# Two attention layers on one core: row maxima applied head by head, low parts on VectorE, merged value matmuls summed by GpSimd, masks made on chip, first image loaded in halves

### Which function is being tuned?

```python
# layer 0: group norm (8 groups), 4 heads of 16, output projection, residual on the normalized x
xn = group_norm(x)
q, k, v = split(xn @ w_qkv)                       # per head
res = softmax(q @ k.T * 64**-0.5) @ v             # per head
x = (res @ w_out + b_out) + xn
# layer 1: group norm, one head of 64
xn = group_norm(x)
q, k, v = xn @ Wq + bq, xn @ Wk + bk, xn @ Wv + bv
x = xn + softmax(q @ k.T * 64**-0.5) @ v @ Wp + bp
```

### What does the change do?

- **Maxima per head.** `maxima(b, h)` now subtracts the maximum of one head with the two full-array matmuls of `minus_max` that layer 1 already had. The turning matmuls, ScalarE's copy and the 32-row matmuls are gone.
- **Low parts on VectorE.** `qk_minus_hi`, `qk_lo_part` and their mask copies are gone; `q_lo` and `k_lo` run on VectorE for all images.
- **Merged value matmuls.** `v` and `vn1` issue one matmul for each half of the tokens, with high and low weights side by side in 128 and 192 columns. ScalarE copies the products as they are, and GpSimd adds them (`v_sum`, `vn_sum`; `add_row` adds the bias row to the residual).
- **Masks made on chip.** `group` and `member` are built by VectorE and GpSimd in place of a DMA. Buffer fills move from GpSimd's start to behind `x_lo(3)` (`fill_rn`, `ones_vn`) or to VectorE.
- **x of image 0** comes in two DMAs of 32 channels each, on SyncE's and ScalarE's queue. The small vectors move into the second parameter DMA.
- **K ahead of Q** for image 0, in two banks with copies of their own.
- The lists of all engines and the bank table are rewritten, the counts of dummy matmuls too.

```diff
+            def masks():
+                dve_then(nc.vector.memset(signs[:], 1.0))
+                dve_then(nc.vector.memset(spread[:], 0.0))
+                dve_then(nc.vector.memset(group[:], 1.0))
...
+                nc.vector.memset(group[C:128, :], 1.0 / C).then_inc(group_zero, 1)
...
-            sp.dma_start(par[:, 0:END_A], params[:, 0:END_A]).then_inc(a_in, 16)
+            sp.dma_start(xin[0:C // 2, 0, :], x[0:C // 2, 0, :]).then_inc(x_in[0], 16)
...
-            act.dma_start(xin[:, 0, :], x[:, 0, :]).then_inc(x_in[0], 16)
+            act.dma_start(xin[C // 2:C, 0, :], x[C // 2:C, 0, :]).then_inc(x_in[0], 16)
...
-                nc.vector.tensor_reduce(nmax[:, b, :, HW * h], bank("S", b, h)[:, :, :], AX_X, ALU.max,
+                nc.vector.tensor_reduce(nmax[:, b, h, :], bank("S", b, h)[:, :, :], AX_X, ALU.max,
...
+            def maxima(b, h):
+                need(s_max, turn_of(b, h))
...
+                minus_max(bank("T", b, h), nmax[:, b, h, :])
...
+            def v_sum(b):
+                pool.wait_ge(v_copied, b + 1)
+                pool_wait()
...
+                nc.gpsimd.tensor_tensor(v0[:, b, :, :, 0:HD], high, low, ALU.add).then_inc(v_ready, 1)
...
+                nc.gpsimd.tensor_tensor(vn[:, b, :, 0, 0:C], vn_parts[:, b, :, 1, :], vn_parts[:, b, :, 0, :],
+                                        ALU.add).then_inc(vn_ready, 1)
...
-            keep_warm(27); hop(0); keep_warm(11); hop(1); keep_warm(6); weights_vp(); keep_warm(5); hop(2)
-            keep_warm(12); qk_(0); v(0); y_input(0); keep_warm(3); qk_(1); v(1); keep_warm(3)
+            keep_warm(25); hop(0); keep_warm(12); hop(1); keep_warm(24); k_first(); keep_warm(3); q_first()
+            y_input(0); keep_warm(12); hop(2); keep_warm(3); v(0); keep_warm(4)
```

More of the change, by code:

```diff
@@ L158, in build @@
         eye = sb("eye", [128, 128])
+        group = sb("group", [128, 128])
+        signs = sb("signs", [C, BN])
+        place = sb("place", [C, MEMBERS])
+        member = sb("member", [C, MEMBERS, BN])
         warm = sb("warm", [128, 1])
@@ L439, in weights_vp_hi @@
                 nc.scalar.copy(wvn_h[:, 0, :], flat("WV")[:, 0:C]).then_inc(wvp_hi, 1)
-                nc.scalar.copy(row_s[:], flat("WV")[:, C:2 * C]).then_inc(wvp_hi, 1)
+                nc.scalar.copy(row[:], flat("WV")[:, C:2 * C]).then_inc(wvp_hi, 1)
             def x_hi(b):
@@ L784, in scores_step @@
                 mm = pe.matmul(bank("S", b, h)[:, t, :], qk[rows(h), b, 0, t * HALF:(t + 1) * HALF],
-                               qk[rows(h), b, 2] if low else qk[rows(h), b, 1, :], start=(t == 0 and not low),
+                               kl[rows(h), b] if low else qk[rows(h), b, 1, :], start=(t == 0 and not low),
                                stop=(t == 1 and low), skip_group_check=True)
@@ L827, in attend @@
                         scores_wait(b, h)
-                for t in range(2):
-                    for name, b, h in tiles:
-                        if name == "T":
-                            scores_t_max(b, h, t)
                 for t in range(2):
@@ new lines, in _ @@
+            attend(("T", 2, 0), ("T", 2, 1), ("S", 3, 2), ("S", 3, 3)); pv(1); maxima(2, 2); maxima(2, 3)
+            y(0); attend(("S", 3, 0), ("S", 3, 1), ("T", 2, 2), ("T", 2, 3)); v(3); hop(3); maxima(3, 2)
+            maxima(3, 3); maxima(3, 0); pv(2); maxima(3, 1)
+            attend(("T", 3, 2), ("T", 3, 3), ("T", 3, 0), ("T", 3, 1)); y_input(1); y_input(2); y_input(3)
+            y(1); y(2); k1(0); q1(0); hop(4); pv(3); hop(5); scores1(0); vn1(0); y(3); scores1_t(0); hop(6)
+            q1(1); k1(1); k1(2); q1(2); vn1(1); vn1(2); pv1(0); scores1(1); scores1(2); q1(3); k1(3); vn1(3)
@@ L953, in _ @@
+            scores1_t(1); scores1_t(2); scores1(3, 0); scores1(3, 1); pv1(1); pv1(2); scores1_t(3, 0)
             scores1_t(3, 1); pv1(3, 0); pv1(3, 1)
@@ L970, in twice @@
         return np.concatenate([w, w], axis=0)
-    size = C // GROUPS
-    put("group", np.kron(np.eye(GROUPS), np.ones((size, size))), slice(0, C))
-    put("group", 1.0 / C, slice(C, 128))
-    own = np.arange(C) % size
-    member = np.eye(size)[own]
-    sextuple = np.array([1, -1, 1, 1, -1, 1])
-    put("member", (member[:, :, None] * sextuple).reshape(C, HOPW), slice(0, C))
     for i, vec in ((V_SCALE0, L0_conv_gn_scale), (V_BIAS0, L0_conv_gn_bias),
```

308 lines of the change are left out of this document (151 added, 157 removed).

### What did one profiled run look like?

One profiled execution on the slowest core, in us unless ns is written; L12 is line 12 of the kernel. 1 busy time (PEld: TensorE's weight loads), 2 busy tenths in 40 slices (PEclk: granted clock), 3 DMA queues, 4 the chain that ended last, 5 costly groups with the idle time before them and its releaser, 6 DMA issues.

```text
span 49.6 us, 1286 instructions
## 1 busy us (share of the span) xinstructions
PE 44.9 (91%) x483; PEld 38.5 (78%) x483; DVE 35.2 (71%) x96; ACT 30.7 (62%) x72; POOL 18.8 (38%) x45
## 2 busy tenths in 40 slices
PE   1999999999789999999999998998999999999900
PEld 2999899796678885787845778487899999999800
DVE  0046999526999297959499894899989869945330
ACT  0498384667539796469993399673995966433300
POOL 5799978789872000000004450808545000000000
PEclk9999999999999999999999999999999999999999
DMA  0386000000000000000000000000000000010101
GB/s 0 103 232 214 34 0 0 0 0 13 0 0 0 0 0 0 0 13 0 7 0 0 0 0 13 0 0 7 0 0 0 7 0 25 28 53 13 53 0 53
DMA packets 1255, 1.07 MB, mean 22 GB/s; under 512 B 160, under 2 KB 1056, under 8 KB 1248
## 3 DMA queue, kind: packets, MB, share of 16 engines
q1 hardware_dynamic: 1024, 0.82, 5.6%
q10 hardware_dynamic: 224, 0.16, 1.0%
HBM read 0.72 MB, written 0.26 MB: 20 GB/s over the span
## 4 chain that ended last, share of the span: by engine, by line
PE 58%; POOL 13%; DVE 12%; issue 7%; ACT 4%; DVEq 0%; POOLq 0%
PE bank L928 7%; PE bank L936 7%; PE bank L784 6%; DVE nmax L629 5%; PE bank L917 4%; PE bank L814 4%; POOL rstd L355 4%; PE bank L818 3%; POOL xs L394 3%; PE bank L866 3%; PE bank L757 3%; DVE mv L568 3%; PE bank L858 2%; POOL tb L369 2%; ACT xn L483 2%
## 5 line engine op out<-in xcount | busy, mean ns | idle before, releaser
L629 DVE TENSOR_REDUCE nmax<-bank 128x2 fp32r<-128x512 f32 x16 | 10.0, 685 | 3.8 <-PE bank L784 3.8
L355 POOL TENSOR_TENSOR rstd<-mv,half 64x1 f32<-64x1 f32 (+1 forms) x7 | 4.1, 592 | 13.4 <-DVE mv L568 12.9
L478 ACT ACTIVATE pt<-bank 128x512 f32<-128x512 f32 x16 | 8.3, 598 | 0.7 <-PE bank L818 0.7
L936 PE MATMUL bank<-idle 128*128 128x128 bf16 x69 | 7.1, 269 | 1.0 <-POOL idle L323 1.0
L936 PEld LDWEIGHTS bank<-idle 128*128 128x128 bf16 x69 | 6.0, 129 | 1.1 <-POOL idle L323 1.0
L784 PE MATMUL bank<-qk 32*128 32x256 f32 x64 | 4.7, 299 | 0.5 <-ACT qk L461 0.4
L843 PE MATMUL bank<-pt,v 128*32 128x256 f32 x64 | 4.3, 385 | 0.0
L928 PE MATMUL bank<-vn,pt 128*128 128x65 f32 x32 | 4.3, 274 | 0.0
L784 PEld LDWEIGHTS bank<-qk 32*128 32x128 f32 x64 | 3.5, 183 | 0.9 <-ACT qk L461 0.6
L928 PEld LDWEIGHTS bank<-vn,pt 128*128 128x128 f32 x32 | 4.0, 191 | 0.1
L818 PE MATMUL bank<-qk 32*128 32x256 f32 x64 | 4.0, 276 | 0.0
(11 more groups left out here) (113 smaller groups left out, 121.5 us busy)
## 6 DMA issues: line engine op xcount, KB each, us to landing
par<-params_dram SPq DMA_DIRECT2D x1, 288.0 KB, 2.8
out_dram<-res SPq DMA_DIRECT2D x4, 64.0 KB, 1.5
xin<-x_dram SPq DMA_DIRECT2D x1, 128.0 KB, 2.9
par<-params_dram ACTq DMA_DIRECT2D x1, 96.0 KB, 2.8
par<-params_dram SPq DMA_DIRECT2D x1, 64.0 KB, 2.0
xin<-x_dram ACTq DMA_DIRECT2D x1, 64.0 KB, 2.2
xin<-x_dram SPq DMA_DIRECT2D x1, 64.0 KB, 2.6
```

What stands on the lines that cost most here:

```text
L355: nc.gpsimd.tensor_tensor(rstd[:, layer, a:z], mv[:, layer, a:z, 1], half[:, a:z], ALU.pow).then_inc(rstd_ready, 1)
L478: nc.scalar.activation(pt[:, b, h, :, :], bank("T", b, h)[:, :, :], ACT.Exp, scale=SCALE).then_inc(exp_done, 1)
L629: nc.vector.tensor_reduce(nmax[:, b, :, HW * h], bank("S", b, h)[:, :, :], AX_X, ALU.max, negate=True).then_inc(s_max, 1)
L936: pe.matmul(banks[WARM][:, 0, 0:128], idle[:, :], idle[:, :], start=True, stop=True)
```

### How fast was the old version?

| what | before |
|---|---|
| median of 3 runs | 51.36 us (51.36 to 51.44) |
| the profiled execution's own time | 51.36 us |
| its span, first to last instruction | 49.6 us |
| busy share of the span | TensorE 91%, VectorE 71%, ScalarE 62%, GpSimd 38% |
| mean granted TensorE clock | 1.0 |

### Did it help?

The edit saved 2.8% of the run time.

The changed kernel takes 50.06 us by median (49.81 to 50.74, 4 runs), the kernel before took 51.4 beside it: a ratio of 0.9723 (95% interval 0.97 to 0.9747), 1.4 us less. Forecast were 49.1 us, with 48.1 to 50.5. The time lies in the range, the gain is 0.9 short of the 2.3 forecast. Ratios here leave out executions more than 1.5% slower than the fastest of the same kernel; the one profile of `d2_dummies_row` was such an execution (from K to the first S it took 3.93 us, the changed kernel 2.59) and is not read.

What follows compares the result with a forecast made beforehand. The bound changes by stage: GpSimd in the head, TensorE and VectorE in layer 0's attention, waits in the turn, TensorE in the tail. Marks carried through end TensorE 2.3 us earlier: 51.36 - 2.3 = 49.1 us, range 48.1 to 50.5.

Steps and rivals of the forecast that it cites:

- Head: Start to first S: first power about 4.92 us, K at 7.1 (1.0 earlier), S at 9.6 against 10.82.
- the 0.15: Head: gain in us taken for loading image 0's x as two halves on two queues.
- No gain in the head: Rival, head: dummies stay at 0.116 us behind `hop(1)`, K at 8.4, S at 10.9, time 50.4; chance 0.12.
- Attention: Layer 0: VectorE's list of 15.2 us, nearly without gaps, puts the last maximum's end at 25.6, against 26.04.
- the rival on TensorE: Attention of layer 0: bundles at 0.064 us a matmul rather than 0.046 add 2.0; 52.9 at 0.08; chance 0.06.
- T and S bundles: Attention of layer 0, TensorE: 112 matmuls in four-head bundles at 5.2 us, 16 in two-head bundles at 1.0.
- Turn: Into layer 1: `xn1(0)` from 28.02 to 26.2 us, `pv(3)` from 31.31 to 29.5, `hop(6)` from 36.58 to 34.3.
- I take off 0.5: Turn, `pv(3)` to `hop(6)`: 0.5 us off the earlier 5.27, for a divide no longer meeting x low.
- the sums hold x low: Rival, turn: GpSimd's new sums delay x low and collide with VectorE, 0.9 to 1.1 us, time 50.1; chance 0.15.
- Behind `hop(6)`: From `hop(6)` to `scores1(1)`: 20 matmuls at 0.12 us, from 34.3 to 36.7.
- a sign of being wrong: Signs against the forecast: dummies at 0.116 us, GpSimd sums above 0.6, TensorE waiting for `vn_sum`, VectorE gaps ending on S.
- Tail and sums: Tail: 64 matmuls, 7.7 us, plus 0.4 of waits, TensorE ends at 44.8; each GpSimd sum 0.45 us.

Runs made afterwards that it cites:

- d2_dummies_row: Changed kernel with 8 and 14 dummies in place of 12 and 24, and GpSimd's `add_row(0)` behind `vn_sum(0)`: ratio 0.9584 to the kernel before.
- a4_fills_first: Changed kernel with the fills of `rn` and `vn` put back ahead of GpSimd's first power: ratio 0.9838 to the kernel before.
- c1_half_maxima: Changed kernel with layer 0's maxima taken over 128 of the 256 keys, relieving VectorE: ratio 0.966 to the kernel before.
- e1_pairs_twice: Changed kernel with the two maximum matmuls issued twice for the four heads of image 2, loading TensorE: ratio 0.9927 to the kernel before.
- a2_sum_first: Changed kernel with GpSimd's `vn_sum(0)` ahead of layer 1's x lows, and `add_row(0)` behind chain 6's power: ratio 0.9718 to the kernel before.
- a3_low_sum_power: Changed kernel with GpSimd's order x lows of images 1 and 2, `vn_sum(0)`, chain 6's power, `add_row(0)`: ratio 0.9708 to the kernel before.
- d1: Changed kernel with 8 dummies in place of 12 ahead of `hop(1)`, and 14 in place of 24 ahead of K: ratio 0.9727 to the kernel before.
- e0_after_again: The changed kernel run once more, unedited: ratio 0.9711 to the kernel before.
- a1_row_late: Changed kernel with GpSimd's `add_row(0)` moved from ahead of layer 1's x lows to behind `vn_sum(0)`: ratio 0.9712 to the kernel before.

### Why was the prediction right, and where its sum was off?

- **Head: right.** The power at 4.9 (4.80), K at 7.1 (6.92 and 7.23), S at 9.6 (9.50 and 9.82). What K waited for was x low, forecast to end at 6.96 (6.86 and 7.17), and not the dummies. The halves of x landed after 1.7 and 2.0 us, in place of 2.2 for the whole; the Trainium skill's rule on two transfers (SBUF — State Buffer, § "Can I just issue two DMAs to hit both halves?") is borne out in so far as half the bytes took nearly as long. Still, the statistics of image 0 began at 2.81 and 2.85 us where they began at 3.01 before, so the 0.15 that the prediction took off was there. "No gain in the head" did not happen as put, but its mechanism, the pace of dummies, is what moves K by 0.3 to 0.7 us between executions. `a4_fills_first` shows that the fills carry 0.6 us to the end.
- **Attention: right in size, for another reason.** Forecast were 15.2 us from the first maximum to the end of the last; measured 25.85 - 10.59 = 15.26. The prediction got it from VectorE's list, and named TensorE "as tight". `c1_half_maxima` and `e1_pairs_twice` show TensorE to be the one that binds. So the rival on TensorE was right about the bound, and wrong about a slower pace. Two of the prices were off, in opposite senses, and nearly cancel, which is luck. A maximum's pair was priced 0.29 a head, 4.6 in all; by the chain of waits it took 0.43 alone and 0.25 to 0.33 in groups of four and six matmuls, 5.5 in all. T and S bundles were priced by matmul, 5.2 + 1.0; they are paid by step, and all 128 matmuls went in eight bundles of four heads, 0.67 to 0.74 each, 5.5 in all.
- **Turn: the step that failed.** "I take off 0.5, since a divide that took 0.78 rather than 0.29 met x low of image 1 on GpSimd, which now runs later." It runs later, because `add_row(0)` stands ahead of it, and the divide took 0.31 (32.21). But later is where `spread` of chain 6 stands, and the collision moved onto it, 0.72 in place of 0.20. Without the row ahead, 27.27 us from K to `hop(6)` are measured, and 27.2 were forecast. That these meet is in part luck. From `pv(3)` to `hop(6)` 4.8 us were forecast; it took 4.98 (30.04 to 35.02), and in the three runs with the x lows ahead of both sums 4.46, 0.3 under the forecast, for a reason that no run shows. The other 0.4 of the 0.59 were lost ahead of `pv(3)`: `xn1(0)` came at 26.80 (forecast 26.2) and `pv(3)` at 30.04 (29.5), 0.54 late, of which 0.13 are K's. The rival "the sums hold x low" had this piece, with a chance of 0.15. The Trainium skill (SBUF — State Buffer, § Who interferes with whom) says that a VectorE instruction with two SBUF inputs and a GpSimd instruction that reads SBUF shut each other out. The trace agrees: 0.72 beside x low, 0.20 without, in the same place of the program.
- **Behind `hop(6)`: a term mis-sized.** 2.4 us were forecast to `scores1(1)`, 20 matmuls at 0.12. It took 3.02. The matmuls alone are more than that, some 2.7 (`pv1(0)` takes 0.91 of it, `hop(6)`, which the 20 leave out, 0.25), and TensorE waited 0.30 for `vn_sum(0)`, which the prediction had named as a sign of being wrong. They wait for a chain that the prediction did not follow: `hop(6)`, variance, power, and from there both `vn_sum(0)` and VectorE's scale with the low parts behind it. Taking one of the two away changed nothing (`a2_sum_first`: 10.87), so 10.9 us stood in every version that kept `scores1` whole, but for `a3_low_sum_power`, where the sum delays the power.
- **Tail and sums: right.** 7.87 us from `scores1(1)` to TensorE's end, where 7.7 + 0.4 were forecast. A GpSimd sum took 0.46 (assumed 0.45).

Open: whether d1 with the late row gained more than 0.5 us, and why; what made `pv(3)` late; and what sets the moment from which TensorE's dummies are fast. One DMA for x of image 0 and V summed in PSUM were not tried. Of the parts of the change only the moved fills were taken back by themselves; what the maxima per head, the low parts on VectorE and the merged value matmuls are worth singly was not measured.

### What carries over to other kernels?

Cut a trace at marks that repeat and compare the stretches: here the two in the middle repeat to 0.01 us, and an edit worth 0.5 us was plain in them when the times of six runs hid it. A collision of two engines moves when one of them moves: look at what stands next in both lists, before you take the price off. An engine that is busy all the time need not be the bound; relieve it, and load its rival, before you count a saving.

### What the chip showed that I had not expected

- The same dummy matmul takes 0.114 us (25 in 2.85, in the changed kernel) at the start and 0.063 (24 in 1.50, in `e0_after_again`) later. The granted clock stands at 1.00, the 2.4 GHz level, in every window of both. The change came between 4.5 us (`a3_low_sum_power`) and 6.8 us (`a1_row_late`), at a moment that differs between profiles, with dummies back to back ahead of it.
- Matmuls of distinct row groups with different operands, S of two heads and T of two others, start within 0.03 us of each other; a bundle is paid by its steps, 0.2 us the first and 0.11 to 0.12 each of the others. Removing half of the S matmuls, 32 of them, was worth 0.29 us. The Trainium skill (Perfetto Trace Analysis, § Identifying the Most-Contended Engine) warns that the busy share of matmuls is no good measure of how near TensorE is to its limit. The trace agrees: TensorE is busy 15.09 of 15.20 us with those 32 and 15.08 without.
- The time behind TensorE's end was 4.18 to 4.29 us in nine profiles and 4.54 to 4.71 in four. In all of them the last instruction ended 2.46 to 2.49 us behind TensorE, so the difference lies outside of the instructions that a profile shows. It hides edits of a few tenths in the times, and not in the stretches.
